# Loading two steps and all expert weights in order of use, with the weights' work ahead of the third step

## What was changed

- SyncE's queue gets all halves of the first two steps, then the 8 weights, with no wait between them. The fourth halves (m = 3) go to a fourth input buffer, which borrows space of `xb` (row buffers 8 to 15) that the gathers use later. The filler rows of the queues (`no_rows` to `queue`) are written just before the ends of the queues are marked.
- The row sums are taken on ScalarE before VectorE adds the identity, and the identity (1) is added to the bound instead. Adding it takes two instructions an expert in place of four.
- The weights' work moves from slots 16 to 27 into slots 16 to 21, and on TensorE both batches of bounds stand ahead of the third step's scores.
- The loads from m = 4 on are held back to slot 17 + m // 2 - 2 or their buffer's turn.
- `entry` has two buffers; the first picking of tiles is done in one slot.

```diff
-WEIGHTS_AT, HOLD = 16, 18
+SUMS_AT = (16, 16, 16, 16, 17, 17, 18, 18)
+HIGH_AT = (17, 17, 18, 18, 19, 19, 20, 21)
+PLUS_AT = (17, 17, 17, 17, 18, 18, 19, 19)
+LOW_AT = (18, 18, 19, 19, 19, 19, 20, 21)
+BOUNDS_AT, WIDEST_AT, SCALES_AT = (16, 16), (17, 19), (17, 19)
+HOLD = 17
...
-        entry = sb("entry", [P, TS], U32)
+        entry = sb("entry", [P, 2, TS], U32)
...
+        c_first = xb[:, TS:TS + 4, :].rearrange("p (k a) h -> p k (a h)", k=2)
+        x_first = xb[:, TS + 4:TS + 8, :].rearrange("p (k a) h -> p k (a h)", k=2)
...
+        def due(u, slots):
+            return [e for e, slot in enumerate(slots) if slot == u]
+
+        def input_buffer(m):
+            if m == IN_BUFS:
+                return IN_BUFS, 1
+            k = m if m < IN_BUFS else m - 1
+            return k % IN_BUFS, k // IN_BUFS + 1
+
+        def half_before(m):
+            return m - IN_BUFS - 1 if m <= 2 * IN_BUFS else m - IN_BUFS
...
             return [m for m in range(IN_BUFS + 1, 2 * NS)
-                    if u == max(used((m - IN_BUFS) // 2, (m - IN_BUFS) % 2) + 1, HOLD + m - IN_BUFS - 1)]
+                    if u == max(used(half_before(m) // 2, half_before(m) % 2) + 1, HOLD + m // 2 - 2)]
...
             load_ctx(2)
+            load_ctx(3)
             load_x(2)
+            load_x(3)
+            for e in range(E):
+                sp.dma_start(w_stage[e], w_T[e]).then_inc(w_in[e], 16)
+            sp.dma_start(no_rows[:, :], blank).then_inc(blank_in, 16)
...
-            alone(c_scored, 2)
-            load_ctx(3)
-            sp.dma_start(w_stage[0], w_T[0]).then_inc(w_in[0], 16)
-            alone(x_scored, 2)
-            load_x(3)
-            alone(blank_in, 16)
-            for j in range(TS):
-                sp.dma_start(queue[DUMMY + j * P:DUMMY + (j + 1) * P, :], no_rows[:, :]).then_inc(dummy_set, 16)
-            for e in range(1, E):
-                sp.dma_start(w_stage[e], w_T[e]).then_inc(w_in[e], 16)
...
-            nc.gpsimd.memset(xb[:, :, :], 0.0).then_inc(cleared, 1)
+            nc.gpsimd.memset(xb[:, 0:TS, :], 0.0).then_inc(cleared, 1)
...
             def weights_sum(e):
-                act.wait_ge(w_plus, e + 1)
+                act.wait_ge(w_in[e], 16)
...
             def split_high(e):
                 act.wait_ge(w_chain, len(W_CHAIN) * (e // W_BATCH_E + 1))
+                act.wait_ge(w_plus, 2 * e + 2)
...
+                for b in due(u, BOUNDS_AT):
+                    transpose_sums(b)
+                    spread_bounds(b)
                 s = step_at(u, 4)
...
-                for b in weights_batch_at(u, 1):
-                    transpose_sums(b)
-                for b in weights_batch_at(u, 2):
-                    spread_bounds(b)
...
             def weights_plus(e):
-                dve.wait_ge(w_in[e], 16)
-                for c in range(HC):
-                    here = w_stage[e][:, c * (H + P):c * (H + P) + P]
-                    last = tt(here, here, table("ident"), ALU.add)
-                last.then_inc(w_plus, 1)
+                dve.wait_ge(w_summed, e + 1)
+                most = w_stage[e][:, 0:(HC - 1) * (H + P)].rearrange("p (c k) -> p c k", c=HC - 1)[:, :, 0:P]
+                tt(most, most, table("ident").unsqueeze(1).to_broadcast([P, HC - 1, P]), ALU.add).then_inc(w_plus, 1)
+                rest = w_stage[e][:, W_HALF - P:W_HALF]
+                tt(rest, rest, table("ident"), ALU.add).then_inc(w_plus, 1)
...
-                ts(w_diag[:, :], table("ident")[0:W_BATCH_E, 0:W_BATCH_E], w_max[:, :], None, ALU.mult)\
-                    .then_inc(w_widest, 1)
+                ident = table("ident")[0:W_BATCH_E, 0:W_BATCH_E]
+                stt(w_diag[:, :], ident, w_max[:, :], ident, ALU.mult, ALU.add).then_inc(w_widest, 1)
...
-                if s > 0:
-                    dve.wait_ge(queued[(s - 1) % 2], 16 * TS * ((s - 1) // 2 + 1))
-                cp(entry[:, :], entry_f[:, :]).then_inc(route, 1)
+                if s >= 2:
+                    dve.wait_ge(queued[s % 2], 16 * TS * (s // 2))
+                cp(entry[:, s % 2, :], entry_f[:, :]).then_inc(route, 1)
...
-                        if u == picks + k:
+                        if u == (picks + k if g > 0 else picks):
```

More of the change, by code:

```diff
@@ L243, in build @@
         g_set = sem("g_set")
-        c_loaded = [sem(f"c_loaded{k}") for k in range(IN_BUFS)]
-        x_loaded = [sem(f"x_loaded{k}") for k in range(IN_BUFS)]
+        c_loaded = [sem(f"c_loaded{k}") for k in range(IN_BUFS + 1)]
+        x_loaded = [sem(f"x_loaded{k}") for k in range(IN_BUFS + 1)]
         w_in = [sem(f"w_in{e}") for e in range(E)]
@@ L355, in _ @@
             sp.dma_start(bias[:, :], mlp_bias.partition_broadcast(P)).then_inc(bias_in, 16)
-            sp.dma_start(no_rows[:, :], blank).then_inc(blank_in, 16)
             def load_ctx(m):
-                sp.dma_start(c_in[:, m % IN_BUFS, :, :], ctxT[m // 2, m % 2]).then_inc(c_loaded[m % IN_BUFS], 16)
+                k, turn = input_buffer(m)
+                sp.dma_start(c_first if k == IN_BUFS else c_in[:, k, :, :], ctxT[m // 2, m % 2])\
+                    .then_inc(c_loaded[k], 16)
             def load_x(m):
-                sp.dma_start(x_in[:, m % IN_BUFS, :, :], xT[m // 2, m % 2]).then_inc(x_loaded[m % IN_BUFS], 16)
+                k, turn = input_buffer(m)
+                sp.dma_start(x_first if k == IN_BUFS else x_in[:, k, :, :], xT[m // 2, m % 2])\
+                    .then_inc(x_loaded[k], 16)
             load_ctx(0)
@@ L373, in alone @@
                 sp.sem_inc(sp_waited, 1)
-            alone(c_scored, 2)
-            load_ctx(3)
-            sp.dma_start(w_stage[0], w_T[0]).then_inc(w_in[0], 16)
-            alone(x_scored, 2)
-            load_x(3)
-            alone(blank_in, 16)
-            for j in range(TS):
-                sp.dma_start(queue[DUMMY + j * P:DUMMY + (j + 1) * P, :], no_rows[:, :]).then_inc(dummy_set, 16)
-            for e in range(1, E):
-                sp.dma_start(w_stage[e], w_T[e]).then_inc(w_in[e], 16)
             def end_queues():
+                alone(blank_in, 16)
+                for j in range(TS):
+                    sp.dma_start(queue[DUMMY + j * P:DUMMY + (j + 1) * P, :], no_rows[:, :]).then_inc(dummy_set, 16)
                 alone(ends_set, 1)
@@ L396, in fetch_meta @@
                         for j in range(TS)]
-                if g == 0:
+                if g == NS - 1:
                     alone(dummy_set, 16 * TS)
@@ L421, in enqueue @@
                     pool.wait_ge(route, at(ROUTE, s, "var"))
-                pool.indirect_dma_start(queue, bass.IndirectOffsetOnAxis(ap=entry[:, j:j + 1], axis=0),
+                pool.indirect_dma_start(queue, bass.IndirectOffsetOnAxis(ap=entry[:, s % 2, j:j + 1], axis=0),
                                         payload[:, s * TS + j, :], None,
@@ L428, in gather @@
                     pool.wait_ge(cleared, 1)
+                if n == TS:
+                    pool.wait_ge(c_scored, 2 * HC)
+                    pool.wait_ge(x_scored, 2 * HC)
                 if n >= X_BUFS:
@@ L461, in _, with load_ctx, load_x @@
         def _(act):
+            def load_ctx(m):
+                k, turn = input_buffer(m)
+                act.wait_ge(c_scored, 2 * half_before(m) + 2)
+                act.dma_start(c_in[:, k, :, :], ctxT[m // 2, m % 2]).then_inc(c_loaded[k], 16)
+            def load_x(m):
+                k, turn = input_buffer(m)
+                act.wait_ge(x_scored, 2 * half_before(m) + 2)
+                act.dma_start(x_in[:, k, :, :], xT[m // 2, m % 2]).then_inc(x_loaded[k], 16)
             act.wait_ge(const_in, 16)
@@ L550, in slot @@
                     copy_ohT(k)
-                for e in weights_at(u, W_BATCH_E + 3):
+                for e in due(u, SUMS_AT):
+                    weights_sum(e)
+                for e in due(u, HIGH_AT):
                     split_high(e)
-                for e in weights_at(u, 1):
-                    weights_sum(e)
                 for m in loads_at(u, lambda s, h: s * TS + 2 * h + 1):
@@ L584, in score_ctx @@
                 m = 2 * s + c // 2
+                k, turn = input_buffer(m)
+                columns = c_first if k == IN_BUFS else c_in[:, k, :, :]
                 if c % 2 == 0:
-                    pe.wait_ge(c_loaded[m % IN_BUFS], 16 * (m // IN_BUFS + 1))
+                    pe.wait_ge(c_loaded[k], 16 * turn)
                 for j in range(4):
                     last = nc.tensor.matmul(ps_e[ROWS * j:ROWS * (j + 1), 0:BLOCK], encw[:, c, :],
-                                            c_in[:, m % IN_BUFS, c % 2, BLOCK * j:BLOCK * (j + 1)],
+                                            columns[:, c % 2, BLOCK * j:BLOCK * (j + 1)],
                                             start=(c == 0), stop=(c == HC - 1))
@@ L614, in score @@
                 m = 2 * s + c // 2
+                k, turn = input_buffer(m)
+                columns = x_first if k == IN_BUFS else x_in[:, k, :, :]
                 if c % 2 == 0:
```

(12 more changed lines are left out.)

## The program it belongs to

```python
def attn(decoder_states, encoder_states, mlp_weight, mlp_bias):
    w_enc, w_dec = mlp_weight[0][:512], mlp_weight[0][512:]
    enc_proj = encoder_states @ w_enc
    dec_proj = decoder_states @ w_dec
    return dec_proj[:, :, None] + enc_proj[:, None, :] + mlp_bias[0]

def ffn(x, gate_w, expert_w):
    chosen = argmax(einsum('bsh,eh->bse', x, gate_w), axis=-1)
    onehot = one_hot(chosen, 8)
    expert_out = einsum('bsh,efh->bsef', x, expert_w)
    return x + einsum('bsef,bse->bsf', expert_out, onehot)

x = x + attn(layernorm(x), ctx_1024, mlp_weight, mlp_bias)
x = x + ffn(layernorm(x), gate_w, expert_w)
```

## The kernel as it stood

| | |
|---|---|
| time, median of 3 runs (lowest to highest) | 641.61 us (641.6 to 644.48) |
| profiled execution: its time / its span | 647.24 us / 645.3 us |
| granted TensorE clock over the span | 0.918 |
| busy share PE / DVE / ACT / POOL | 88% / 73% / 53% / 66% |
| chain that ended last: PE / DMA / DVE | 73% / 9% / 7% |
| moved by DMA | 145.29 MB, mean 225 GB/s |

### One profiled run, no edit

The page is one execution under the profiler, slowest core; times in us unless marked ns, Lnnn a source line. Parts: engine busy times, 40 slices in busy tenths (PEclk is TensorE's granted clock), DMA queues, the critical chain, the costliest instruction groups (busy, mean ns, idle before and its releaser), DMA issues.

```text
span 645.3 us, 14505 instructions
## 1 busy us (share of the span) xinstructions
PE 566.6 (88%) x3870; PEld 293.6 (45%) x3870; DVE 473.3 (73%) x1438; ACT 343.8 (53%) x671; POOL 423.4 (66%) x404
## 2 busy tenths in 40 slices
PE   4621636999999999999999999999999979999993
PEld 2200213455555555555555555555555545555551
DVE  4250599878787878787878787878787958786761
ACT  1030877555555555555545555555555646666640
POOL 4431564767777777777777777777777777657331
PEclk9555556999999999999999999999999989999997
DMA  7999877687888888889898898886826464433110
GB/s 301 370 307 378 325 286 226 170 288 206 289 239 288 233 269 260 270 254 289 233 275 241 265 265 241 248 300 213 244 86 184 85 181 168 128 121 123 64 81 12
DMA packets 59114, 145.29 MB, mean 225 GB/s; under 512 B 32796, under 2 KB 33180, under 8 KB 49824
## 3 DMA queue, kind: packets, MB, share of 16 engines
q0 software_dynamic: 25776, 67.54, 34.2%
q10 hardware_dynamic: 8064, 58.72, 27.6%
q1 hardware_dynamic: 25200, 18.11, 9.7%
HBM read 112.42 MB, written 35.83 MB: 230 GB/s over the span
## 4 chain that ended last, share of the span: by engine, by line
PE 73%; DMA 9%; DVE 7%; issue 4%; POOL 3%; ACT 1%; SPq 1%; POOLq 0%; ACTq 0%; DVEq 0%
PE ps_mm L710 49%; PE ps_lnT L689 8%; PE ps_e L588 5%; PE ps_bcast L681 4%; DMA xb<-in_x,meta 4%; PE ps_x L618 4%; DMA c_in<-in_ctxT 3%; DVE w_all L825 2%; POOL queue L422 2%; DMA x_in<-in_xT 2%; DMA queue<-payload,entry 1%; PE ps_rows L672 1%; PE ps_route L658 1%; PE ps_x L626 1%; DVE res L1062 1%
## 5 line engine op out<-in xcount | busy, mean ns | idle before, releaser
L710 PE MATMUL ps_mm<-w_all,hiT 128*128 x1080 | 322.9, 381 | 0.0
L710 PE MATMUL ps_mm<-w_all,loT 128*128 x540 | 205.0, 380 | 0.0
L432 POOL DMA_INDIRECT xb<-in_x,meta x136 | 145.5, 1070 | 70.4 <-issue 31.9
L422 POOL DMA_INDIRECT queue<-payload,entry x128 | 134.4, 1050 | 78.9 <-DVE payload L942 44.8
L536 ACT ACTIVATE hiT<-ps_lnT 128x512 f16<-128x512 f32 x135 | 80.6, 597 | 186.6 <-PE ps_lnT L689 186.6
L438 POOL DMA_INDIRECT out<-res,meta x135 | 136.4, 1010 | 64.3 <-issue 35.4
L1062 DVE SCALAR_TENSOR_TENSOR res<-ps_mm,pick_scale,xb 128x512 f32<-128x512 f32 x135 | 101.3, 751 | 91.3 <-PE ps_mm L710 89.3
L710 PEld LDWEIGHTS ps_mm<-w_all,hiT 128*128 128x128 f16 x1080 | 99.8, 98 | 126.4 <-issue 25.4
L506 ACT ACTIVATE junk<-xb,meta 128x512 bf16<-128x512 f32 x136 | 97.0, 713 | 23.3 <-DMA xb<-in_x,meta 22.7
L528 ACT ACTIVATE ln<-xb,ln_bias,rstd 128x512 f32<-128x512 f32 x135 | 108.3, 803 | 0.0
L1048 DVE SCALAR_TENSOR_TENSOR xb<-xb,delta,ps_bcast 128x512 f32<-128x512 f32 x136 | 100.4, 738 | 6.0 <-PE ps_bcast L681 5.9
(11 more groups left out here) (113 smaller groups left out, 445.2 us busy)
## 6 DMA issues: line engine op xcount, KB each, us to landing
c_in<-in_ctxT ACTq DMA_DIRECT2D x28, 1024.0 KB, 7.3
x_in<-in_xT ACTq DMA_DIRECT2D x28, 1024.0 KB, 8.6
w_all<-in_w_T SPq DMA_DIRECT2D x8, 1024.0 KB, 18.6
c_in<-in_ctxT SPq DMA_DIRECT2D x4, 1024.0 KB, 13.6
x_in<-in_xT SPq DMA_DIRECT2D x4, 1024.0 KB, 13.5
meta<-queue SPq DMA_DIRECT2D x136, 3.0 KB
xb<-in_x,meta POOLq DMA_INDIRECT x136, 6.5
out<-res,meta POOLq DMA_INDIRECT x135
```

Source lines behind the costliest of these rows:

```text
L422: pool.indirect_dma_start(queue, bass.IndirectOffsetOnAxis(ap=entry[:, j:j + 1], axis=0), payload[:, s * TS + j, :], None, bounds_check=en ...
L432: pool.indirect_dma_start(xb[:, n % X_BUFS, :], None, x_rows, bass.IndirectOffsetOnAxis(ap=meta[:, n, 0:1].bitcast(U32), axis=0), bounds_c ...
L710: last = nc.tensor.matmul(ps_mm[:, n % 2, :], lhs[:, n % 2, xs], w[:, bass.ds(e, 1), here].rearrange("p a h -> p (a h)"), start=(k == 0), ...
```

## Timing with the edit

The kernel now needs 1.5% less time.

The changed kernel takes 632.7 us (median of 5 runs, 631.21 to 636.4) where the kernel before takes 642.57 us on the same chip (median of 5 runs; the 641.61 above is that of the first three). The ratio is 0.9845, with a 95% interval of 0.982 to 0.987: 1.5% less, or 9.9 us. The profiled execution of the changed kernel took 636.4 us, with a span of 634.1 us against 645.3 us before.

The account below looks back on a forecast made before the run. The start was taken to bound the gain, with TensorE the limit from the first expert matmul on. Steady flow near 104 us instead of 123 gave a gain of 15 to 19 us, taken as 17: 624.5 us, range 616 to 634.

Parts of the forecast that it names:

- TensorE limits from the first tiles on, so the gain at the start reaches the end: Expert matmuls, from 114.95 us on: TensorE's work stays unchanged, so the start's gain reaches the end almost whole.
- The weights leave the path: Start-up: the last weight lands near 49 us and all weights' work is done near 68 to 70 us.
- After that the third step's tokens end last, and steady flow begins once the ninth tile is gathered: Start-up, behind the weights: third step's tokens end last; steady flow begins near 104 us where it began near 123.
- The third step's queue writes near 74 us and the gather near 93: Third step's routing: queue writes near 74 us instead of 83.58, first gather needing them near 93 instead of 103.31.
- From the gather to the steady flow: First tiles: ninth tile's squares precede third tile's normalisation, so after the gather near 93 us steady flow begins near 104.

## Afterwards

### Why the prediction was right in its direction and its range, and too high by 7 us in its gain

The forecast was 624.5 us, a gain of 17, in a range of 616 to 634; measured were 632.7 us and a gain of 9.9.

**The main cause of the outcome.** Before, the chain to the first tile ran through VectorE's low parts of the weights, the last of which ended at 108.85 us; after, no weight is in it, and the steady flow waits for the gather of the ninth tile, which comes at 98.76 us. The steady flow of tiles starts 11.4 us earlier (VectorE's last operation on the fourth tile is at 117.59 us instead of 128.95) and this lead reaches the last tile as 11.1 us. Two parts of the change make the gain, in about equal halves, and each, put back, moves that gather back. With the weights' split alone put back in its old slots the kernel took 640.31 us (gather at 104.71), and with SyncE's load order and its waits alone put back 639.93 (gather at 103.86), where the kernel before took 645.57: ratios of 0.9922 and 0.9909 against 0.9845 for the whole change. With both put back the ratio was 0.9988 (0.9964 to 1.0013), with the gather at 110.26. So the rest of the change (row sums ahead of the identity, fewer instructions for it, the second buffer for `entry`, the earlier loads from the fourth step on) brings nothing measurable as a whole. In that run the weights were ready 5.7 us earlier than before (103.15 for 108.85) and the gather came 7 us later (110.26 for 103.31), so it is the sum of a gain and a loss.

**TensorE limits from the first tiles on, so the gain at the start reaches the end: right in what it gave.** The lead was 11.4 us at the fourth tile and 11.1 at the last. But TensorE is not the limit all the time: both kernels stall later on where a square on ScalarE waits for a late gather ahead of a normalisation (TensorE idle for 3.40 us near 522 us before, 2.07 near 511 us after). The lead survived because both have these stalls; the swap told below took some 7 us out of them.

**The weights leave the path: right.** The last low part ends at 73.9 us (forecast: 68 to 70; before: 108.85), and the first expert matmul starts at 93.33 us, inside the 88 to 95 forecast. One effect was not foreseen. VectorE's low parts of 2.34 us stretched GpSimd's queue writes: one issued 0.1 us after a low part began took 3.08 us instead of 0.97. With the split in its old slots the eight writes of the third step took 16.5 us, and out of its way 10.3. The stretch has not gone: it now falls on the first tiles' gathers, of which four take 1.92 to 3.01 us, and costs nothing there, as they wait for their fetch anyway. The Trainium skill, in "SBUF — State Buffer", section "Who interferes with whom", says that a VectorE instruction with two SBUF inputs contends with a GpSimd instruction that reads SBUF. The low part has two such inputs, the write takes its row numbers from SBUF, and the trace agrees: the 3.08 us write ended 0.85 us after the low part it met.

**After that the third step's tokens end last, and steady flow begins once the ninth tile is gathered: right as a mechanism.** TensorE was idle for 7.7 us after the first tile's matmuls, as the ninth tile's square waited 7.9 us for its gather ahead of the third tile's normalisation. With the square and the normalisation swapped the second tile was multiplied at 96.45 us instead of 106.32, and the kernel took 626.56 us, 9 us less; 2.3 us of that were won by the fourth tile, and the rest at later stalls of the same kind.

**The third step's queue writes near 74 us and the gather near 93: this step failed.** They came at 82.57 and 98.76 us, so the gather was 4.6 us earlier than before and not 10. The forecast took the data as the limit. The data was ready at 78.5 us, 4.5 us later than taken, because the routing stood longer behind the weights' work than thought (TensorE waited 4.59 us for a copy behind ScalarE's high parts, ScalarE 3.37 us for VectorE's last low part). The writes then waited 4 us more behind the gathers of the first tiles on the same GpSimd queue. These waited for the first fetch of queue rows, 8 transfers of 3 KB, which took 26.3 us after the last was issued. The forecast put this wait at nothing, as it had been before: there the first gather was issued 8.3 us after the fetch began, and the other seven did not wait. But before, that fetch fell by luck into a lull of the bulk loads, which sank to 1 GB/s. The change issues the fourth step's loads earlier, which removed the lull, and the fetch ran beside loads at some 410 GB/s. With SyncE's old load order put back it was as slow (25.85 us). With the loads from the fourth step on held back the gathers waited no more from the fourth on, the queue writes started at 79.40 us, and the collision moved to the next fetch (7.34 us instead of 1.57): the kernel took 639.08 us, no gain. From the writes to the gather the forecast took 19 us and the run 16.2, since no low part stretched the writes; this gave 2.8 of the 8.6 us back. The Trainium skill, in "DMA: Bandwidth & Descriptors", section "Issuing engines are not separate DMA queues", says that transfers started by different engines run on the same 16 DMA engines and interleave. The trace agrees: the fetch was on SyncE's queue and the loads on ScalarE's.

**From the gather to the steady flow: nearly right.** The forecast put the third tile's flow 11 us behind the gather; its matmuls began at 111.56, 12.8 us behind. So the flow was forecast to start 19 us earlier (104 for 123 us) and did so by 11.4 (111.56 for 122.92). Of the 7.6 us missing, the later gather is 5.8 and this interval 1.8. From start to end the forecast let 2 us go (19 to 17). In the profiled executions 0.3 went (11.4 to 11.1); the medians of all runs differ by 9.9.

**Not settled:** which part of the fetch's 26 us is waiting behind bulk packets and which the gathers' own traffic beside it; no run separates them, though with the later loads held back the gathers' traffic was there too and the last five did not wait. The earlier loads from the fourth step on were not put back to their old rule alone, so the gain without the slow fetch is not known. Nor was it tried to write the third step's rows ahead of the first tiles' gathers.

### What to carry to other kernels

When a start-up stage gets shorter, follow the new last chain through the small transfers too: once 8 MB of weights were out of the way, a fetch of 24 KB held the chain for 26 us, and closing the lull of the bulk loads had made it slow. In an engine's fixed order, put work on what has arrived ahead of work that waits for a transfer. Undo each part alone and all together: here two parts carried half of the gain each, and the others a gain and a loss that cancelled. When the time with all parts put back equals the time before, compare the traces too.

### What the runs showed of the hardware

- A fetch of eight 3 KB blocks ended 30.6 us after its first issue (50.23 to 80.8 us) beside loads at about 410 GB/s on another queue. Where it met a lull, the first gather behind it went 8.3 us after its first issue and the eighth, 18.1 us after it, had not waited for it.
- A GpSimd indirect write of 0.97 us took up to 3.08 us when issued just after the start of a 2.34 us VectorE operation with two SBUF inputs, but still 0.97 when issued within 0.05 us of its start (91.30 against 91.25 us).
- A stall of the tile flow costs more than its idle time: in the changed kernel's late stall TensorE was idle for 2.07 us, the granted clock of the 10 us window around it was 0.83, and 12 matmuls took 4.28 us, against 2.59 for the next tile. Without the stall the tiles were 3.7 us further.
